# Cross attention's output projection as split passes, turned back per batch, and a new order of the experts' preparations

**Profiler page.** One profiled execution on the slowest core, in us unless ns is written; L12 is line 12 of the kernel. 1 busy time (PEld: TensorE's weight loads), 2 busy tenths in 40 slices (PEclk: granted clock), 3 DMA queues, 4 the chain that ended last, 5 costly groups with the idle time before them and its releaser, 6 DMA issues.

```text
span 504.8 us, 8872 instructions
## 1 busy us (share of the span) xinstructions
PE 490.2 (97%) x3026; PEld 409.5 (81%) x3026; DVE 350.2 (69%) x905; ACT 294.0 (58%) x617; POOL 185.8 (37%) x249
## 2 busy tenths in 40 slices
PE   8999999999999999999999999999989999998997
PEld 4888888888888889788887777777768889886885
DVE  5577867776788786733737676685896523777997
ACT  2446666655666666546455554656536547376773
POOL 4234333333544336512533442544540242530221
PEclk9999999999999999999999999999999999998999
DMA  7900000000000030003600000000000000003200
GB/s 217 314 28 1 3 0 2 1 1 1 1 0 2 2 91 4 1 1 90 174 0 1 23 21 23 7 16 22 21 1 2 2 0 1 1 0 107 63 21 22
DMA packets 18770, 16.28 MB, mean 32 GB/s; under 512 B 3068, under 2 KB 14622, under 8 KB 18726
## 3 DMA queue, kind: packets, MB, share of 16 engines
q1 hardware_dynamic: 18725, 15.71, 11.1%
HBM read 15.17 MB, written 0.54 MB: 31 GB/s over the span
## 4 chain that ended last, share of the span: by engine, by line
PE 79%; DVE 12%; ACT 5%; issue 3%; POOL 1%; ACTq 0%; DVEq 0%; POOLq 0%
PE psum L1466 68%; PE psum L1651 6%; PE psum L1697 3%; DVE pT_lo L1197 3%; DVE neg_max L1174 2%; DVE xhat L958 1%; ACT pT_hi L852 1%; PE psum L1477 1%; ACT probs L843 1%; DVE e_on L1057 1%; DVE bn L947 0%; DVE e_og L1061 0%; ACT h_full L735 0%; DVE x L1142 0%; PE psum L1566 0%
## 5 line engine op out<-in xcount | busy, mean ns | idle before, releaser
L843 ACT ACTIVATE probs<-psum,neg_max 128x592 f32<-128x592 f32 (+4 forms) x128 | 82.3, 643 | 86.1 <-DVE neg_max L1174 85.9
L1174 DVE TENSOR_REDUCE neg_max<-psum 128x1 f32<-128x592 f32 (+4 forms) x128 | 80.0, 626 | 37.8 <-PE psum L1466 37.3
L534 POOL TENSOR_SCALAR probs<-probs,rdenom 128x589 f32<-128x589 f32 x64 | 49.0, 766 | 93.3 <-DVE rdenom L1191 93.3
L1466 PE MATMUL psum<-k_hi,q_hi 128*128 128x296 f32 (+1 forms) x192 | 70.7, 368 | 2.0 <-ACT probs L843 1.7
L1197 DVE TENSOR_TENSOR pT_lo<-psum,pT_hi 128x512 fp32r<-128x512 f32 (+1 forms) x80 | 53.1, 681 | 25.8 <-ACT pT_hi L852 25.5
L735 ACT ACTIVATE h_full<-psum,M_b 128x512 f32<-128x512 f32 x64 | 43.7, 689 | 32.7 <-PE psum L1466 26.9
L1466 PE MATMUL psum<-k_hi,q_lo 128*128 128x296 f32 (+1 forms) x192 | 59.1, 308 | 0.0
L1466 PE MATMUL psum<-k_lo,q_hi 128*128 128x296 f32 (+1 forms) x192 | 58.8, 306 | 0.0
L1466 PE MATMUL psum<-z_hi,w_hi 128*128 128x512 f32 x120 | 55.4, 462 | 0.6 <-issue 0.2
L852 ACT CAST pT_hi<-psum 128x512 fp32r<-128x512 f32 (+1 forms) x80 | 45.1, 585 | 9.4 <-PE psum L1651 9.4
L1466 PE MATMUL psum<-pT,values 128*128 128x128 f32 (+3 forms) x128 | 48.0, 457 | 0.0
(11 more groups left out here) (265 smaller groups left out, 1074.2 us busy)
## 6 DMA issues: line engine op xcount, KB each, us to landing
M_w<-M_w_dram SPq DMA_DIRECT2D x8, 256.0 KB, 2.7
g_bc<-g_rows SPq DMA_DIRECT2D x8, 256.0 KB, 3.3
F_W1e<-F_W1e_dram SPq DMA_DIRECT2D x4, 256.0 KB, 2.7
F_W2e<-F_W2e_dram SPq DMA_DIRECT2D x4, 256.0 KB, 3.0
x<-x_dram SPq DMA_DIRECT2D x2, 256.0 KB, 3.0
X_WqT<-X_WqT_dram SPq DMA_DIRECT2D x1, 512.0 KB, 7.4
X_WkT<-X_WkvT_dram SPq DMA_DIRECT2D x1, 512.0 KB, 8.2
X_WvT<-X_WkvT_dram SPq DMA_DIRECT2D x1, 512.0 KB, 5.4
```

Source lines behind the costliest of these rows:

```text
L534: g.tensor_scalar(probs[hd.p][:, i, 0:S + C], probs[hd.p][:, i, 0:S + C], rdenom[:, hd.p, i:i + 1], 1.0, ALU.mult, ALU.mult).then_inc(prob ...
L843: a.activation(dst, src, ACT.Exp, bias=neg_max[:, hd.p, i:i + 1], accum_out=sums[:, hd.p, i:i + 1]).then_inc(exp_done, 1)
L1174: v.tensor_reduce(neg_max[:, hd.p, i:i + 1], scores, axes, ALU.max, negate=True).then_inc(max_ready, 1)
L1466: return nc.tensor.matmul(out, lhsT, rhs, start=start, stop=stop, skip_group_check=True)
```

**Starting point.**

- time, median of 3: 506.45 us
- profiled execution: 506.61 us, span 504.8 us
- TensorE matmul busy: 490.2 us, 97%
- VectorE busy: 350.2 us, 69%
- ScalarE busy: 294.0 us, 58%
- GpSimd busy: 185.8 us, 37%
- chain that ended last: TensorE 79%, VectorE 12%, ScalarE 5%, issue 3%

**Task.**

```python
# layer 0
x = x + linear_attention(layernorm(x))                  # A
q = layernorm(x) @ Wq + bq                              # X: 8 heads of 128, per batch
kv = concat([x_media, x_latents]) @ Wkv + bkv           # 77 context rows and 512 tokens
out = softmax(q k^T / sqrt(128)) @ v                    # 8 heads side by side, 1024 wide
x = x + out @ Wo + bo                                   # the projection that is changed
x = x + a * ffn(x) + (1 - a) * two_experts(x)           # F
# layer 1
x = x + causal_attention(layernorm(x))                  # D: 8 query heads, one key and value head
x = x + masked_cross_attention(layernorm(x), ctx)       # E
x = x + mixture(layernorm(x))                           # M: 8 experts of 512, 2 picked per token
```

**Modification.** The folded X_V is held as two float32r halves. ScalarE now writes the weighted tokens as u_hi, VectorE makes u_lo, and the projection becomes three passes of 512 columns with the weights X_V as the stationary operand, so that its result has the channels on partitions. Per batch, after eight heads, ScalarE copies the bank to xo, TensorE turns it back by four transposes, and VectorE adds it to x. The pieces of F in the X heads move one head later, and the order of F_ITEMS changes. GpSimd makes both halves of an expert's first weights in one D head (heads 16 to 23, instead of one half in each of 16 to 31), splits the second weights half an expert later, and the last two pieces of the gates' chain come one pair later.

```diff
-    4: [("keys", "X", 1)], 5: [("limits",)], 6: [("E_kv",)], 7: [("X_bias",)], 13: [("F_main",)],
-    8: [("x_add", "X", 0)], 9: [("stats", "F", 0)], 10: [("hat", "F", 0)], 11: [("turnx", "F", 0)],
-    12: [("split", "F", 0), ("F_gate", 0)], 14: [("F_split", 0, 0)], 15: [("F_split", 0, 1), ("F_bias", 0)]}
+    4: [("keys", "X", 1)], 5: [("limits",)], 6: [("E_kv",)], 7: [("X_bias",)], 13: [("F_main",), ("split", "F", 0), ("F_gate", 0)],
+    8: [("x_copy", 0)], 9: [("x_add", "X", 0)], 10: [("stats", "F", 0)], 11: [("hat", "F", 0)], 12: [("turnx", "F", 0)], 14: [("F_split", 0, 0)], 15: [("F_split", 0, 1), ("F_bias", 0)]}
...
-    ("x_add", "X", 1), ("stats", "F", 1), ("chunk", 3), ("hat", "F", 1), ("chunk", 4), ("chunk", 5),
-    ("turnx", "F", 1), ("chunk", 6), ("split", "F", 1), ("F_gate", 1), *chunks(7, 10), ("F_split", 1, 0),
-    *chunks(10, 12), ("F_out", 0), ("stats", "D", 0), *chunks(12, 14), ("hat", "D", 0), ("F_split", 1, 1),
+    ("x_copy", 1), ("chunk", 3), ("x_add", "X", 1), ("stats", "F", 1), ("chunk", 4), ("hat", "F", 1), *chunks(5, 7),
+    ("turnx", "F", 1), ("chunk", 7), ("split", "F", 1), ("F_gate", 1), *chunks(8, 11), ("F_split", 1, 0),
+    ("chunk", 11), ("F_out", 0), ("stats", "D", 0), *chunks(12, 14), ("hat", "D", 0), ("F_split", 1, 1),
...
-M_LATE = {2: M_CHAIN_ITEMS[1]} | {2 * i: items for i, items in enumerate(M_CHAIN_ITEMS[2:], 3)}
+M_AT = [*range(6, 32, 2), 34, 36]
+M_LATE = {2: M_CHAIN_ITEMS[1]} | dict(zip(M_AT, M_CHAIN_ITEMS[2:]))
...
-        X_A, X_V = (at(n, [P, H, P], W_AT + i * 2 * KB2) for i, n in enumerate(("X_A", "X_V")))
+        X_A = at("X_A", [P, H, P], W_AT)
+        X_V_hi, X_V_lo = at("X_V_hi", [P, H, P], W_AT + 2 * KB2, F32R), at("X_V_lo", [P, H, P], XW_AT, F32R)
...
+        u_hi = [at(f"u_hi{p}", [P, S], EXP_AT + (6 + p) * KB2, F32R) for p in range(2)]
+        u_lo = [at(f"u_lo{p}", [P, S], Q_AT + p * KB2, F32R) for p in range(2)]
         uT = [sb(f"uT{p}", [P, S]) for p in range(2)]
+        xo = uT
...
+        XO_BANK = (X_L, X_U)
...
-                if n % NM:
-                    return
-                if u < NE:
+                if n % NM and 0 <= u < NE:
                     return w2_split(u)
                 e = u - NE
-                if not 1 <= e <= NE - 2:
+                if n % NM or not 1 <= e <= NE - 2:
...
-                m_split(gh - HEADS)
+                if gh < HEADS + NE:
+                    m_split(2 * (gh - HEADS))
+                    m_split(2 * (gh - HEADS) + 1)
...
-                a.copy(flat(X_V[:, 4 * i:4 * i + 4, :]), bank[X_W]).then_inc(w_v, 1)
-
-            do = {"turnx": turnx, "tokens": tokens, "keys": x_keys, "X_values": x_values, "F_gate": f_gate, "hidden": f_gelu, "chunk": lambda n: f_gelu(n + 2),
+                a.copy(flat(X_V_hi[:, 4 * i:4 * i + 4, :]), bank[X_W]).then_inc(w_v, 1)
+
+            def x_copy(b):
+
+                act.wait_ge(o_mm, H * (b + 1))
+                a.copy(xo[b][:], bank[X_W]).then_inc(xo_s, 1)
...
-                a.copy(uT[hd.p][:], bank[X_U if hd.kind == "X" else D_U]).then_inc(u_ready, 1)
+                if hd.kind == "X":
+                    a.copy(u_hi[hd.p][:], bank[X_U]).then_inc(u_ready, 1)
+                else:
+                    a.copy(uT[hd.p][:], bank[D_U]).then_inc(u_ready, 1)
...
-                dve.wait_ge(o_mm, H * (b + 1))
+                dve.wait_ge(xo_s, 2 * b + 2)
                 dve.wait_ge(x_written[b], bias)
-                v.tensor_tensor(x[b][:], tiled(bank[X_W]), x[b][:], ALU.add).then_inc(x_written[b], 1)
+                v.tensor_tensor(x[b][:], tiled(bank[XO_BANK[b]]), x[b][:], ALU.add).then_inc(x_written[b], 1)
+
+            def x_values(i):
+
+                dve.wait_ge(w_v, 2 * i + 1)
+                v.tensor_tensor(flat(X_V_lo[:, 4 * i:4 * i + 4, :]), bank[X_W], flat(X_V_hi[:, 4 * i:4 * i + 4, :]),
+                                ALU.subtract).then_inc(w_v, 1)
+
+            def weighted_lo(gh):
+
+                dve.wait_ge(u_ready, 2 * gh + 1)
+                if gh >= 2:
+                    dve.wait_ge(o_mm, gh - 1)
+                v.tensor_tensor(u_lo[gh % 2][:], bank[X_U], u_hi[gh % 2][:], ALU.subtract).then_inc(u_ready, 1)
...
+                if gh:
+                    weighted_lo(gh - 1)
...
+            def x_project(gh):
+
+                hd = Head(gh)
+                pe.wait_ge(u_ready, 2 * gh + 2)
+                if hd.h == 0 and hd.b:
+                    pe.wait_ge(xo_s, 1)
+                mm3(bank[X_W], X_V_hi[:, hd.h, :], X_V_lo[:, hd.h, :], u_hi[hd.p][:], u_lo[hd.p][:], hd.h == 0,
+                    hd.h == H - 1).then_inc(o_mm, 1)
+
+            def x_rows(kind, b):
+
+                if kind == "X":
+                    pe.wait_ge(xo_s, 2 * b + 1)
+                    for i in range(NT):
+                        last = nc.tensor.transpose(tile_of(XO_BANK[b], i), xo[b][:, i * P:(i + 1) * P], ident)
+                    last.then_inc(xo_s, 1)
+
             def project(gh):
 
                 hd = Head(gh)
-                bk, w = (X_W, X_V) if hd.kind == "X" else (D_W_BANK, D_Wo)
-                pe.wait_ge(u_ready, gh + 1)
-                if hd.kind == "D":
-                    if gh > HEADS:
-                        pe.wait_ge(d_added, gh - HEADS)
-                elif hd.h == 0 and hd.b:
-                    pe.wait_ge(x_written[0], W_X)
-                for i in range(NT):
-                    last = mm(tile_of(bk, i), uT[hd.p][:, i * P:(i + 1) * P], w[:, hd.h, :],
-                              i == 0 and (hd.kind == "D" or hd.h == 0), hd.kind == "D" or hd.h == H - 1)
+                pe.wait_ge(u_ready, HEADS + gh + 1)
+                if gh > HEADS:
+                    pe.wait_ge(d_added, gh - HEADS)
+                for i in range(NT):
+                    last = mm(tile_of(D_W_BANK, i), uT[hd.p][:, i * P:(i + 1) * P], D_Wo[:, hd.h, :], i == 0)
                 last.then_inc(o_mm, 1)
+
+            do["x_add"] = x_rows
...
-                        pe.wait_ge(w_v, 2)
-                    project(gh - 1)
+                        pe.wait_ge(w_v, 4)
+                    x_project(gh - 1)
...
+                elif gh == 9:
+                    pe.wait_ge(x_written[0], W_X)
+                elif gh == 12:
                     pe.wait_ge(ln_xT, ln_index("F", 0) + 1)
-                elif gh == 12:
+                elif gh == 13:
...
-            project(HEADS - 1)
+            x_project(HEADS - 1)
```

More of the change, by code:

```diff
@@ L334, in build @@
         m_w2_ld = sem("m_w2_ld")
+        xo_s = sem("xo")
         w2_hi_s, w2_ready = sem("w2_hi"), sem("w2_ready")
@@ L778, in x_values @@
                 act.wait_ge(w_v_mm, i + 1)
-                a.copy(flat(X_V[:, 4 * i:4 * i + 4, :]), bank[X_W]).then_inc(w_v, 1)
-            do = {"turnx": turnx, "tokens": tokens, "keys": x_keys, "X_values": x_values, "F_gate": f_gate, "hidden": f_gelu, "chunk": lambda n: f_gelu(n + 2),
+                a.copy(flat(X_V_hi[:, 4 * i:4 * i + 4, :]), bank[X_W]).then_inc(w_v, 1)
+            def x_copy(b):
+                act.wait_ge(o_mm, H * (b + 1))
+                a.copy(xo[b][:], bank[X_W]).then_inc(xo_s, 1)
+            do = {"turnx": turnx, "tokens": tokens, "keys": x_keys, "X_values": x_values, "x_copy": x_copy, "F_gate": f_gate, "hidden": f_gelu, "chunk": lambda n: f_gelu(n + 2),
                   "E_q": e_q_piece, "E_exp": e_exp_piece, "E_t": e_t_piece,
@@ L1331, in _ @@
             tokens(0)
-            do["limits"] = limits_and_alpha
+            x_values(0)
+            do["limits"], do["X_values"] = limits_and_alpha, x_values
             for gh in range(HEADS):
                 more = gh + 1 < HEADS
+                if gh:
+                    weighted_lo(gh - 1)
                 x_turned_lo(gh, 0)
@@ L1354, in _ @@
                     x_query_lo(gh + 2)
+            weighted_lo(HEADS - 1)
             def high_half(n):
@@ L1585, in x_values @@
                 if i:
-                    pe.wait_ge(w_v, 1)
+                    pe.wait_ge(w_v, 2)
                 for h in range(4 * i, 4 * i + 4):
@@ L1681, in x_weigh @@
                     if gh:
-                        pe.wait_ge(u_ready, gh)
+                        pe.wait_ge(u_ready, 2 * gh)
                 pe.wait_ge(pT_hi_s, hd.c0 + k + 1)
@@ L1705, in d_weigh @@
                     pe.wait_ge(d_v_ready, hd.b + 1)
-                    pe.wait_ge(u_ready, gh)
+                    pe.wait_ge(u_ready, HEADS + gh)
                 pe.wait_ge(pT_dve if k % 2 else pT_act, 2 * (gh - HEADS) + k // 2 + 1)
@@ L1859, in _ @@
                     pe.wait_ge(w_bias, 1)
-                elif gh == 11:
+                elif gh == 9:
+                    pe.wait_ge(x_written[0], W_X)
+                elif gh == 12:
                     pe.wait_ge(ln_xT, ln_index("F", 0) + 1)
-                elif gh == 12:
+                elif gh == 13:
                     pe.wait_ge(f_pick, 1)
```

**Outcome.** The edit cost 0.91% of the run time.

The kernel became slower: 510.64 us, the median of 13 runs (508.43 to 513.36), against 505.71 us before (504.13 to 508.56). The ratio is 1.0091, with a 95% interval of 1.007 to 1.0111; ratios here are estimated from the single runs and can differ a little from the quotient of two medians. The range of the prediction ended at 506.2.

A forecast was written before the change was run, and what follows sets the result against it. It took TensorE, busy for 97% of the span, as the bound where the change acts. Projection -3.2, turn back +1.0, late-piece heads +0.5, feed-forward +0.8, gates -1.9: -2.8 us, giving 503.6 us, range 501.2 to 506.2.

The forecast's parts named there:

- The projection's price: Cross attention heads: old projection about 0.90 us, new 0.70 us, so 0.20 us less on each of 16 heads, 3.2 us.
- The strongest way to the other side: Extra subtraction delays pT_lo, 0.3 us on each of 16 heads, plus new gate wait: about 508 us; slower by over 0.2%: 0.10.
- The new wait for the broadcast gates: Experts' stage: gates turned later make the broadcast gates land later with little slack, giving a new wait; no separate size.
- I allow 0.5 us in all: Cross attention heads with late pieces on VectorE: the extra subtraction does not always fit, 0.5 us more in all.
- The feed-forward term: Feed-forward stage: batch 1's chain gets a copy, a turn and a later gate; the xhat wait may grow about 0.8 us.
- Moving the splits of the experts' weights only fills idle GpSimd time, about zero: GpSimd's splits of the experts' first and second weights: moving them was claimed to cost or gain about zero.
- The gates' term: Experts' stage: turning the gates one pair later removes TensorE's 1.3 us wait and some slower matmuls behind it, 1.9 us gained.

**Why the prediction was wrong.**

**Main cause.** The kernel took 510.64 us and not the 503.6 us predicted because three pieces that were moved off TensorE's own path made TensorE wait: 1.68 us in cross attention head 13 for a mean that GpSimd made late, 2.27 us in the feed-forward stage and 2.63 us in the experts' stage for a normalised tile of VectorE. Before the change the same places held 0, 0 and 0.83 us. (These lengths are of the slowest execution; where the code of the feed-forward stage was left as changed, two other executions waited 1.75 and 1.87 us there.) In the profiled execution each of the three also drew some microseconds at the 1.2 GHz level. With the three repaired by changes of order alone, the projection and its 16 extra subtractions kept, the kernel took 503.79 us, 6.85 us less than changed and 2.1 us under the 505.90 us of before beside it (ratio 0.997, 0.9945 to 0.9995).

**The projection's price was right, what it yields was not.** The prediction took 0.90 us for the old projection and 0.70 us for the new one in each of 16 heads, and 0.5 us for each batch's turn back. The new projection takes 0.69 us from start to start, and a turn back 0.44 us with the change of type behind it. By these prices heads 1 to 11, with one turn back in them, should be 1.7 us shorter together; they became 0.96 us shorter. So 0.07 us a head is lost elsewhere in them; where, no run isolates. With the three waits repaired, the early halves of the first weights and the later gates taken out, so that the projection and the moved feed-forward pieces were left, the kernel took 505.44 us, as much as before (505.83).

**The strongest way to the other side was the wrong one.** It named 0.3 us per head, from the extra subtraction in VectorE's ring. In plain heads the subtraction cost 0.07 us on average at most, by the sum above, and not 0.3, and heads 14 and 15 together are 0.20 us shorter than before. The new wait for the broadcast gates that it named did come, 0.98 us on VectorE. The time it named, about 508 us, is on the right side and 2.6 us short, and its main mechanism is not what happened.

**The first failed step is "I allow 0.5 us in all" for the heads with late pieces.** It was not read from the table which pieces meet in one head. Head 13 alone became 3.56 us longer (10.21 to 13.77 us in the profiled executions, slower matmuls included): it now holds the 2.3 us split of the main weights ahead of the mean for the gate, on one in-order engine. With the gate put ahead of the splits it took 12.23 us, and the kernel 509.34 us; 2.0 us more than before remain, as the cast ahead of the gate's logits on VectorE takes 1.50 us beside the same splits. And the low half of the folded weights, 0.69 us of VectorE before head 0's score maxima, was not in the sum; TensorE waits 1.04 us in head 0, which became 1.21 us longer.

**The feed-forward term was mis-sized.** The prediction took 0.8 us more waiting from the longer chain; the stretch from head 15's context tokens to the first causal projection became 4.19 us longer, and about 2.1 us longer in two executions with the same code there and no dip of the clock. The chain did get only 1.9 us later, but it carried the gate, the gate carries the weights' transfer, and VectorE stood waiting for that transfer with the output sum of the other batch behind it. With VectorE's order changed so that the sum does not stand behind the transfer, the stretch took 50.79 us (50.61 before the change) and the kernel 507.30 us.

**"Moving the splits of the experts' weights only fills idle GpSimd time, about zero" failed, in both directions.** GpSimd's idle time was looked at, and not which VectorE instruction runs beside it. Four normalisations of 128 by 128 take 1.11 us alone, 2.91 us beside one pair of splits, and 4.74 us beside two. The second weights' splits half an expert later put two pairs on the last layer norm of batch 1, and TensorE waited 2.63 us: with them put back alone the kernel took 507.37 us, 3.3 us less. The first weights' halves early took three splits off another norm (3.85 to 1.11 us) and are worth 2.3 us: 503.79 us with them, 506.05 us without. With them early, TensorE's wait of 1.64 us for that norm is gone. The Trainium skill, "SBUF — State Buffer", section "Who interferes with whom", says that which of the two engines issues first decides who is blocked. Here VectorE is the one that is held up (GpSimd's halves beside these norms take 1.04 us and 1.26 to 1.29 us), and the difference between three placements of the same splits agrees with an exclusive hold.

**The gates' term was mis-sized.** The 1.3 us wait did vanish as predicted, but waits of 0.83 and 0.26 us for other operands came in its place, and the first product with the broadcast gates waits 0.98 us for their transfer on VectorE. The prediction took 1.9 us of gain; with the gates put back in their old places, and the rest of the kernel the same, it took 505.44 us and not 506.05, so the gain is none.

**The clock's cost was left out of the waits.** The prediction priced new waits at their length. In the 13 runs of the changed kernel the mean granted clock falls in three groups, and the times with it: 0.996 to 0.997 with 508.4 to 509.1 us, 0.993 with 510.5 to 511.2 us, and 0.990 with 513.1 to 513.4 us, steps of about 2.1 and 2.5 us. The traces say the same: the stretch over the causal heads took 123.79 us with a dip behind the 1.64 us wait and 122.11 us with the same wait and no dip. A wait that draws a dip costs about 1.7 to 2.5 us more than its length.

**What to carry to other kernels.**

When a table moves work off the critical engine, go through it engine by engine, in order: what stands in front of the piece that someone waits for, and what runs on the neighbour engine at that moment. Keep GpSimd's wide operations on SBUF away from the VectorE instructions that feed TensorE; their place is worth more than their number. In a kernel like this one, at 97% TensorE, price a new wait of the size seen here (1.3 to 2.6 us) at its length, and again at about 2 us for the clock, with a chance for the second.

**What the runs showed of the hardware.**

The dip behind a wait is not certain. In the profiled executions, waits of 1.66, 1.68 and 1.70 us in head 13 were each followed by a window at 0.83, and so was the one of 2.6 us in the experts' stage (0.83 to 0.86, in three executions) and the one of 2.27 us in the feed-forward stage; but waits of 1.75 and 1.87 us in the feed-forward stage of two of the experiments were followed by none, and the 1.64 us wait in the causal heads drew one before the change and none in the run with the halves spread. The 1.3 us wait for the gates drew one before and none in the run with the gates back in their places, and the waits of 1.25 to 1.28 us in head 13 drew none in four executions. What decides this the runs do not show; it is most of why one kernel's times are spread over 5 us. The Trainium skill, "TensorE: Matmul & The Clock Gate", section "What's actually happening", says that the throttled state is the default and activity releases it; the runs agree in so far as every dip seen stands behind an idle stretch and ends while TensorE is busy.

VectorE's slowdown beside GpSimd was not limited to the normalisation: the cast of z_hi, 0.43 us alone, took 1.22 us in the changed kernel's head 13 and 1.50 us with the gate first. It did not touch every instruction: the two subtractions for pT_lo in the same head, which read one operand from PSUM, ran beside a split too (191.04 us) and took 1.29 us, as the pair at 44.35 us did with GpSimd idle. And GpSimd is not always spared: in the experts' stage one low half took 1.61 us (460.09 us) where its like take 1.27.
